# One transformer block on one core: the value product of attention regrouped, and the routing of the experts in bf16 pieces

## The diff under test

The value product of a head goes by nine rounds of four strips instead of twelve steps: strip w takes query tile w of the first half (w + 1 key tiles) and then query tile 3 - w of the second half (8 - w key tiles). The groups V0 to V3 have 3, 2, 3 and 1 rounds, and V0 moves next to V1; B1 moves behind V3, and P1 ahead of V2. A round waits for the latest exponential and diagonal that its four products need. In the division the four tiles of the second half are written in reverse.

In the expert part, VectorE no longer writes the normalized rows: it computes the negative mean times the inverse deviation, and ScalarE writes the rows. The logits are computed with a tile of tokens as weights and the 8 gate columns moving, per 512 tokens, into one bank in the order in which they are used; the copy, the four transposes and the second copy that rearranged them go. The counts, the 0/1 place tables and the token table are bf16; numbers that need more bits go in pieces (row and tile of a token, block and place), and the share of an expert as three bf16 pieces in a table product of its own, behind the first block's first product (second choices: at block 7). The computation of the shares moves behind the token table.

```diff
-VALUES = ((0, 4), (4, 6), (6, 9), (9, NS))
+TURNS = [[(0, i, kt) for kt in range(i + 1)] + [(1, 3 - i, kt) for kt in range(8 - i)] for i in range(4)]
+ROUNDS = len(TURNS[0])
+NEEDS = [max(ST.index((c, kt, max(0, kt - 4 * c) * P)) for c, i, kt in (TURNS[w][r] for w in range(4))) for r in range(ROUNDS)]
+VALUES = ((0, 3), (3, 5), (5, 8), (8, ROUNDS))
 ORDERS = (
-    "Y2 M1 O0 A0 a0 Y3 Y4 Y5 B0 V0 b0 Y6 Y7 Y8 M0 P0 V1 A1 a1 Y9 Y10 Y11 B1 V2 b1 P1 V3 N0 N1",
-    "Y2 M1 P2 O0 Y3 Y4 Y5 P3 V0 Y6 Y7 Y8 M0 P4 V1 P5 Y9 Y10 Y11 P6 V2 P7 V3 N0 N1",
-    "Y2 M1 O0 A0 a0 Y3 Y4 Y5 B0 V0 b0 Y6 Y7 Y8 M0 V1 A1 a1 Y9 Y10 Y11 B1 V2 b1 V3 N0 N1",
-    "Y2 M1 O0 Y3 Y4 Y5 V0 Y6 Y7 Y8 M0 V1 Y9 Y10 Y11 V2 V3 N0 N1",
+    "Y2 M1 O0 A0 a0 Y3 Y4 Y5 B0 b0 Y6 Y7 Y8 M0 P0 V0 V1 A1 a1 Y9 Y10 Y11 P1 V2 V3 B1 b1 N0 N1",
+    "Y2 M1 P2 O0 Y3 Y4 Y5 P3 Y6 Y7 Y8 M0 P4 V0 V1 P5 Y9 Y10 Y11 P6 V2 P7 V3 N0 N1",
+    "Y2 M1 O0 A0 a0 Y3 Y4 Y5 B0 b0 Y6 Y7 Y8 M0 V0 V1 A1 a1 Y9 Y10 Y11 V2 V3 B1 b1 N0 N1",
+    "Y2 M1 O0 Y3 Y4 Y5 Y6 Y7 Y8 M0 V0 V1 Y9 Y10 Y11 V2 V3 N0 N1",
 )
...
-                    for u in range(*VALUES[v]):
-                        c, kt, lo = ST[u]
-                        pe.wait_ge(exp_done, h * NS + u + 1)
-                        if u in DIAGONAL:
-                            pe.wait_ge(causal, h * ND + DIAGONAL.index(u) + 1)
-                        for i in range(lo // P, 4):
-                            last = pe.matmul(acc[32 * i:32 * i + 32, c * P:(c + 1) * P], vst[:, n % 2, kt, j, :],
-                                             prob[:, u, i * P:(i + 1) * P], start=(kt == 0), stop=(kt == 4 * c + i))
+                    for r in range(*VALUES[v]):
+                        pe.wait_ge(exp_done, h * NS + NEEDS[r] + 1)
+                        pe.wait_ge(causal, h * ND + sum(u <= NEEDS[r] for u in DIAGONAL))
+                        for w in range(4):
+                            c, i, kt = TURNS[w][r]
+                            last = pe.matmul(acc[32 * w:32 * w + 32, c * P:(c + 1) * P], vst[:, n % 2, kt, j, :],
+                                             prob[:, c * 4 + kt, i * P:(i + 1) * P], start=(kt == 0), stop=(kt == 4 * c + i))
...
-                    for c in range(DC):
-                        for n in range(NW):
-                            last = pe.matmul(ps[6][32 * n:32 * n + 32, :], gw[:, c, :], yT[:, c, n * W:(n + 1) * W],
+                    for t in range(4 * n, 4 * n + 4):
+                        for c in range(DC):
+                            last = pe.matmul(ps[2][:, t * E:(t + 1) * E], yT[:, c, t * P:(t + 1) * P], gw[:, c, :],
                                              start=(c == 0), stop=(c == DC - 1))
...
-                    pe.matmul(out, before, f[:], start=True, stop=False)
+                    pe.matmul(out, before[:], f[:], start=True, stop=False)
                     for s in range(1, TT):
-                        pe.matmul(out[:, s:TT, :], ones, f[:, 0:TT - s, :], start=False, stop=(s == TT - 1))
+                        pe.matmul(out[:, s:TT, :], ones[:], f[:, 0:TT - s, :], start=False, stop=(s == TT - 1))
...
+                def share_table(c, out):
+                    pe.wait_ge(wtab_ready, c + 1)
+                    for t in range(TT):
+                        last = pe.matmul(out[:, 0:3 * K_BLOCKS], place_hot[c][:, t, :], wtab[:, t].rearrange("p c b -> p (c b)"),
+                                         start=(t == 0), stop=(t == TT - 1))
+                    last.then_inc(wtab_ps, 1)
...
+                        if i == 0:
+                            share_table(0, ps[4])
...
+                        pe.wait_ge(res_ready, 5)
+                        share_table(1, ps[6][:, D:2 * D])
...
+                def normalized(n):
+                    act.wait_ge(norm_ready, n + 1)
+                    if n == 0:
+                        act.wait_ge(at_turned, NW * DC)
+                    for t in range(4 * n, 4 * n + 4):
+                        act.activation(xn[:, t, :], h[:, t, :], ACT.Identity, scale=rstd[:, t:t + 1],
+                                       bias=nmr[:, t:t + 1]).then_inc(xn_ready, 1)
...
-                    for t in tiles:
-                        dve.tensor_scalar(xn[:, t, :], h[:, t, :], mv[:, t, 0:1], rstd[:, t:t + 1],
-                                          ALU.subtract, ALU.mult).then_inc(xn_ready, 1)
+                    dve.scalar_tensor_tensor(out=nmr[:, 4 * n:4 * n + 4], in0=mv[:, 4 * n:4 * n + 4, 0], scalar=-1.0,
+                                             in1=rstd[:, 4 * n:4 * n + 4], op0=ALU.mult, op1=ALU.mult).then_inc(norm_ready, 1)
...
-        place_hot = [attT[:, c, :].rearrange("p (t s) -> p t s", s=P) for c in range(2)]
-        tab = sb("tab", [P, TT, 4, K_BLOCKS])
+        place_hot = [attT[:, c, :].rearrange("p (t s) -> p t s", s=P).bitcast(BF16)[:, :, 0:P] for c in range(2)]
+        tab = sb("tab", [P, TT, 5, K_BLOCKS], BF16)
+        wtab = sb("wtab", [P, TT, 3, K_BLOCKS], BF16)
```

More of the change, by code:

```diff
@@ L852, in divide @@
                     dve.wait_ge(rcp_ready, h + 1)
-                    dst = att[:, b * BT:(b + 1) * BT, (g * J + j) * CON:(g * J + j + 1) * CON]
-                    dve.tensor_tensor(dst, o[:, :, 0:CON], rcp[:].rearrange("p (t a) -> p t a", a=1).to_broadcast([P, BT, CON]),
-                                      ALU.mult).then_inc(att_ready, 1)
+                    cols = slice((g * J + j) * CON, (g * J + j + 1) * CON)
+                    over = rcp[:].rearrange("p (t a) -> p t a", a=1)
+                    dve.tensor_tensor(att[:, b * BT:b * BT + 4, cols], o[:, 0:4, 0:CON], over[:, 0:4].to_broadcast([P, 4, CON]), ALU.mult)
+                    dve.tensor_tensor(att[:, b * BT + 4:(b + 1) * BT, cols][:, ::-1], o[:, 4:8, 0:CON],
+                                      over[:, 4:8].to_broadcast([P, 4, CON]), ALU.mult).then_inc(att_ready, 1)
                 for t in range(BT):
@@ L910, in experts @@
         yT = attT
-        gw = sb("gw", [P, DC, 32])
+        nmr = sb("nmr", [P, TT])
+        gw = sb("gw", [P, DC, E])
         lgs = sb("lgs", [P, W])
@@ L920, in experts @@
         cb, rb = att[:, 4:4 + C_RING, :], att[:, 4 + C_RING:4 + C_RING + R_RING, :]
-        place_hot = [attT[:, c, :].rearrange("p (t s) -> p t s", s=P) for c in range(2)]
-        tab = sb("tab", [P, TT, 4, K_BLOCKS])
-        R = {n: sb("r_" + n, [P, TT, E]) for n in ("lg", "ex", "p", "eq", "cd", "f1", "f2", "p2")}
+        place_hot = [attT[:, c, :].rearrange("p (t s) -> p t s", s=P).bitcast(BF16)[:, :, 0:P] for c in range(2)]
+        tab = sb("tab", [P, TT, 5, K_BLOCKS], BF16)
+        wtab = sb("wtab", [P, TT, 3, K_BLOCKS], BF16)
+        R = {n: sb("r_" + n, [P, TT, E]) for n in ("lg", "ex", "p", "eq", "cd", "p2")}
+        F12 = [sb(f"f{c}", [P, TT, E], BF16) for c in range(2)]
+        PRES = [sb(f"pres{c}", [P, E], BF16) for c in range(2)]
+        IN = [sb(f"in{c}", [P, TT], BF16) for c in range(2)]
+        parts = [sb(f"part{i}", [P, TT], BF16) for i in range(3)]
+        rest = sb("rest", [P, TT])
+        places = sb("places", [P, P], BF16)
+        ones = sb("ones", [P, P], BF16)
+        before = sb("before", [P, P], BF16)
+        tok = sb("tok", [P, K_BLOCKS])
+        rowno = sb("rowno", [P, 1])
+        tileno = sb("tileno", [P, TT])
         S = {n: sb("s_" + n, [P, TT]) for n in ("mx", "sum", "r", "m1", "m2", "c", "w1", "w2", "t", "q",
-                                                "pos0", "pos1", "blk0", "blk1", "in0", "in1")}
+                                                "pos0", "pos1", "blk0", "blk1")}
         M = {n: sb("m_" + n, [P, E, E]) for n in ("sim", "ms", "eq", "cd", "map", "id", "t", "lt")}
-        V = {n: sb("v_" + n, [P, E]) for n in ("pres0", "pres1", "prim", "neg", "bs", "c", "go", "stay", "to", "tot",
+        V = {n: sb("v_" + n, [P, E]) for n in ("prim", "neg", "bs", "c", "go", "stay", "to", "tot",
                                                "nb0", "nb1", "first0", "first1", "end0", "end1")}
@@ L937, in experts @@
         sidx = sb("sidx", [P, K_BLOCKS], mybir.dt.uint32)
-        ones, before, places = (k["mask_qk"][:, i * P:(i + 1) * P] for i in range(3))
+        places_f, before_f, ones_f = (k["mask_qk"][:, i * P:(i + 1) * P] for i in range(3))
         iot = sb("iot", [P, E])
@@ L941, in experts @@
         blocks = sb("blocks", [P, K_BLOCKS])
-        token = sb("token", [P, TT])
         nowhere = sb("nowhere", [P, 2])
-        F12, WT = (R["f1"], R["f2"]), (S["w1"], S["w2"])
+        WT = (S["w1"], S["w2"])
         rows_y = nc.dram_tensor("rows_y", (B * T, 2 * D), F32, kind="Internal").ap()
@@ L957, in experts @@
          blk_turned, yh_ready, up_ps, sg_ready, hm_ready, hm_turned, hmh_ready, dn_ps, res_ready,
-         fin_ready, sum_ready, dve_step, const2, pool_step, gw_zero, gw_ready, lg_raw, lg_taken, prim_ready) = (sem(n) for n in (
+         fin_ready, sum_ready, dve_step, const2, pool_step, gw_ready, share_ready, bf_ready, norm_ready, wtab_ready, wtab_ps) = (sem(n) for n in (
```

(107 more changed lines are left out.)

55 lines of the change are left out of this document (26 added, 29 removed).

## What the kernel has to compute

```python
# x: (2, 1, 1024, 256) f32; 16 heads of 16 + 32 (rope) columns; E = 8 experts, K = 2, F = 256
h = tok(x)                                   # token weighting, h keeps the shape of x
y = layernorm(h)
# attention: q, k of 48 columns per head, v of 16, causal
scores = einsum('bhqd,bhkd->bhqk', q, k) * scale
attn = softmax(where(causal, scores, -inf))
h = h + einsum('bhqk,bhkd->bhqd', attn, v) @ W_o
# experts
x = layernorm(h)
probs = softmax(x @ gate_weight.T)           # (2048, 8)
top_w, top_i = top_k(probs, 2); top_w /= sum(top_w)
# experts that are nobody's first choice may be replaced by a similar one (expert_map)
g, u = split(x @ gate_up_proj.T)             # per expert
y_e = (silu(g) * u) @ down_proj.T
h = h + sum over a token's two experts of weight * y_e
```

## Where the time went without the edit

| what | value |
|---|---|
| time, median of 3 runs (lowest to highest) | 838.65 us (836.39 to 839.08) |
| the profiled execution's own time | 838.19 us |
| its span in the profile | 836.4 us |
| busy: TensorE / VectorE / ScalarE / GpSimd | 740.5 / 458.4 / 360.3 / 307.9 us |
| value product (L632), TensorE busy | 106.6 us, 2304 records |

### One profiled run, no edit

The page is one execution under the profiler, slowest core; times in us unless marked ns, Lnnn a source line. Parts: engine busy times, 40 slices in busy tenths (PEclk is TensorE's granted clock), DMA queues, the critical chain, the costliest instruction groups (busy, mean ns, idle before and its releaser), DMA issues. The chain is left out here.

```text
span 836.4 us, 19090 instructions
## 1 busy us (share of the span) xinstructions
PE 740.5 (89%) x6704; PEld 563.4 (67%) x6704; DVE 458.4 (55%) x1387; ACT 360.3 (43%) x894; POOL 307.9 (37%) x659
## 2 busy tenths in 40 slices
PE   6296799999999999999999999999985699999990
PEld 3265578778777777777777777777773546666660
DVE  0936464774764765765765765777375542113341
ACT  1224055555554554554555555554432043443320
POOL 0200027327326326426416416512200174316774
PEclk9587589999999999999999999999996689999996
DMA  8100000000000000000000000000095076423331
GB/s 264 23 1 1 0 2 2 1 3 1 3 2 2 2 2 2 2 2 2 2 2 2 2 2 2 2 2 3 3 332 185 13 214 181 132 91 110 109 90 33
DMA packets 27641, 38.20 MB, mean 46 GB/s; under 512 B 7611, under 2 KB 20032, under 8 KB 27552
## 3 DMA queue, kind: packets, MB, share of 16 engines
q0 software_dynamic: 5888, 17.18, 7.3%
q1 hardware_dynamic: 17440, 15.61, 5.9%
q10 hardware_dynamic: 4224, 4.19, 1.4%
HBM read 27.67 MB, written 10.22 MB: 45 GB/s over the span
## 5 line engine op out<-in xcount | busy, mean ns | idle before, releaser
L726 ACT ACTIVATE prob<-sc 128x512 f32<-128x512 f32 (+3 forms) x384 | 176.0, 490 | 138.6 <-PE sc L594 126.3
L759 POOL TENSOR_SCALAR_AFFINE_SELECT prob<-prob 128x128 f32<-128x128 f32 x256 | 71.2, 295 | 267.1 <-ACT prob L726 265.0
L803 DVE CUSTOM_DVE_ANT_0 mxp<-mxp,mask_qk 128x512 f32<-128x512 f32 (+3 forms) x256 | 121.3, 513 | 54.8 <-PE mxp L573 54.4
L569 PE MATMUL mxp<-khi,qhi 48*128 48x512 f32 (+3 forms) x384 | 146.8, 382 | 3.1 <-DVE qlo L791 1.5
L590 PE MATMUL sc<-qhi,khi 50*128 50x512 f32 (+3 forms) x384 | 145.3, 378 | 1.9 <-DVE qhi L834 1.7
L573 PE MATMUL mxp<-khi,qlo 48*128 48x512 f32 (+3 forms) x384 | 134.3, 350 | 0.0
L571 PE MATMUL mxp<-klo,qhi 48*128 48x512 f32 (+3 forms) x384 | 134.1, 349 | 0.0
L592 PE MATMUL sc<-qlo,khi 48*128 48x512 f32 (+3 forms) x384 | 132.9, 346 | 0.0
L594 PE MATMUL sc<-qhi,klo 48*128 48x512 f32 (+3 forms) x384 | 132.3, 345 | 0.0
L806 DVE TENSOR_REDUCE pmax<-mxp 128x1 f32<-128x512 f32 x128 | 85.7, 686 | 39.1 <-PE mxp L573 38.8
L632 PE MATMUL acc<-prob,vst 128*32 128x128 f32 x2304 | 106.6, 277 | 0.0
(11 more groups left out here) (229 smaller groups left out, 1318.7 us busy)
## 6 DMA issues: line engine op xcount, KB each, us to landing
gu<-in_guT SPq DMA_DIRECT2D x8, 512.0 KB, 7.4
rows_r<-att SPq DMA_DIRECT2D x23, 128.0 KB, 2.6
xT<-in_xT SPq DMA_DIRECT2D x4, 512.0 KB, 7.6
xin<-in_x SPq DMA_DIRECT2D x4, 512.0 KB, 10.4
dn<-in_dnT SPq DMA_DIRECT2D x8, 256.0 KB, 8.1
rows_y<-att ACTq DMA_DIRECT2D x4, 512.0 KB, 5.8
rows_y<-h ACTq DMA_DIRECT2D x4, 512.0 KB, 6.9
yb<-rows_y,gidx POOLq DMA_INDIRECT x46, 4.0
```

The costliest lines, as they stand in the source:

```text
L569: pe.matmul(out, qhi[own, r, q], khi[own, r, keys], start=True, stop=False)
L726: act.activation(prob[:, u, lo:W], sc[u % BANKS][:, lo:W], ACT.Exp, scale=SCALE).then_inc(exp_done, 1)
L759: pool.affine_select(out=block, in_=block, compare_op=ALU.is_ge, fill=0.0, base=0, pattern=[[1, P]], channel_multiplier=-1).then_inc(causa ...
L803: dve.tensor_tensor_reduce(out=chunk, in0=chunk, in1=mask_qk[:, W - w:W], scale=1.0, scalar=LOWEST, op0=ALU.add, op1=ALU.max, accum_out=ro ...
```

## Timing with the edit

New time over old: 0.964, so faster.

The changed kernel takes 808.73 us (median of 4 runs, 805.75 to 808.94) against 838.15 us (836.39 to 839.08): the ratio is 0.964, with a 95% interval of 0.962 to 0.967, so it is 29.4 us faster. The profiled execution took 805.75 us and its span is 804.0 us. One execution of a later variant, the kernel without blanking, was slow (804.12 us) and is left out of that variant's time.

A forecast was written before the change was run, and what follows sets the result against it. TensorE limits attention; behind it the chain runs through VectorE and waits on TensorE. Attention 25, the logits stage 6 and the count and table waits 9 sum to 40 us less: 799 us, between 785 and 813.

The forecast's parts named there:

- TensorE bounds attention, and a step costs the same whether one strip or four are in it: Attention: TensorE busy 96.3 of 100 us; the value product costs 0.215 us a step, by steps and not by products.
- Nine rounds for twelve steps save 20.6 us: Attention's value product: three fewer steps of 0.215 us save 0.65 us a head, 20.6 us over 32 heads.
- the joined groups: Attention: V0 joined to V1 saves a changeover, estimated at 0.1 us a head, 3 us.
- a vanished wait: Attention: the 0.99 us wait ahead of the second projection, in about seven heads, should mostly go: 5 us.
- the stall of the last rounds: Attention, 16 heads with no projection behind Y11: last rounds wait for the last diagonal, about 0.25 us each, costing 4 us.
- the 1.3 us at which the forecast saw the kernel end slower: Attention: combined waits stalling TensorE over 1.3 us a head would end slower, about 842 us; chance of slower 0.03.
- The stage up to the logits gives 6 us: Behind attention: normalization goes to ScalarE and most of the 7.67 us ahead of the logits shrinks; 6 us taken.
- The waits for the counts and the token table go, 9 us: Router: waits of 2.90 and 4.03 us go, share and map work moves behind the gather's start: 9 us.
- In the expert blocks the cheaper second table and the added share tables are even: Expert blocks: the cheaper second table and the added share tables were taken as even.

## Afterwards

### Why the kernel became faster, and by less than forecast

The main cause of the 29.4 us is attention, where nine rounds in a new order of the groups replace twelve steps: with this part of the change alone the kernel took 820.98 us, 2.1% (about 17 us) less than before. Nearly all the rest is the routing in bf16: between the first reduction of the logits and the first list of tokens the changed kernel takes 15.5 us where it took 24.7, and with every bf16 tile set back to float32 it took 830.07 us, 21 us more. The forecast, 40 us less (799 us, between 785 and 813), had the direction and the places, and its range holds the measured 808.73 us. Two of its terms failed, by 5 and 7 us, and a third, a part of the first, was sized too small.

Heads come in four kinds, by the four lines of ORDERS: with two projections and keys and queries to turn; with six projections; with keys and queries to turn alone; with neither. A head's time is read between the turned outputs of successive heads.

*TensorE bounds attention, and a step costs the same whether one strip or four are in it.* Right. A full round costs 0.215 us in the changed kernel (five rounds 1.30 us, four 1.08 us), as a step did. In the kernel before, three steps with 12 products (24 records) and three with 6 (12 records) took the same time:

```profile
460.14 0.86 PE L632 MATMUL acc<-prob,vst 128*32 128x128 f32 x24
...
462.16 0.86 PE L632 MATMUL acc<-prob,vst 128*32 128x128 f32 x12
```

The Trainium skill states in "TensorEngine Tiling (Array Packing)", section "Tiling Modes", that different tiles of the array can load weights and multiply in parallel. The trace agrees, with that 0.86 us for 6 products or 12.

*Nine rounds for twelve steps save 20.6 us, and with the joined groups and a vanished wait attention gives 25 us.* This is the first step that failed. Attention took 496.1 us after 515.4, so 19.3 us less, and 18.6 to 21.0 us less in four more runs with the same attention code. The wait of 0.99 us ahead of a projection did go, in all seven heads. The term that was mis-sized is the stall of the last rounds, counted at 0.25 us in the 16 heads without a projection behind the last score step, 4 us in all. It is larger there, 0.32 and 0.43 us (the last four rounds take 1.40 and 1.51 us instead of 1.08), and it is in the heads with six projections too, where the forecast had none. There GpSimd first finishes the rotary work of a projection, until 256.4 us in the head shown here, and only then blanks the last three diagonals:

```profile
255.54 0.46 POOL L491 TENSOR_TENSOR qk<-roc,ros 128x128 f32<-128x128 f32 x1
...
255.96 0.45 POOL L492 TENSOR_TENSOR qk<-roc,ros 128x128 f32<-128x128 f32 x1
...
256.37 0.79 POOL L762 TENSOR_SCALAR_AFFINE_SELECT prob<-prob 128x128 f32<-128x128 f32 x3
```

TensorE waits 0.84 us for it, and this kind of head takes 18.0 us before and after: its saving of 0.65 us is gone. Without the blanking and its waits the kernel took 791.47 us; four heads took 58.9 us instead of 60.6, so the waits give back 1.7 of the 2.6 us (4 x 0.65) that four heads save. That is 0.42 us a head, far from the 1.3 us at which the forecast saw the kernel end slower than before (at 841 us by its own terms, not 842). A second price is new: with B1 in its later place there are 15 waits of 0.38 us for the row maxima, 5.7 us in all, which the order of before does not have.

*The new order of the groups is worth 8 us: 3 for the joined groups, 5 for the vanished wait.* Too small. Each round waits for the latest of its four diagonals, so the rounds need their values sooner than the steps did. With the nine rounds in the order of before, four heads took 63.1 us against 63.4 before the change and 60.6 with the new order, and the kernel took 824.64 us. In the heads with six projections the saved steps came back as waits of up to 1.24 us for GpSimd, and in those with neither the rounds took 0.64 us longer than they do without a wait. The new order gains 1.00 and 0.65 us in these two kinds. It gains 1.27 us in the first kind, mostly by the wait ahead of the projection, and loses 0.36 us in the third. Whether the order would gain as much with twelve steps, and the whole more with the third line left as it was, was not tried.

*The stage up to the logits gives 6 us.* This is the second step that failed: it gives nothing. From the last head to the first reduction of the logits the changed kernel took 40.1 us, before 36.8, and 37.2 to 38.5 us in three runs with the same products and copies up to there. (In the changed kernel's trace the clock was still at its lower level for the first 5 us or so of this stretch.) Normalization moved to an engine that is slower at it (2.08 us for 512 tokens on ScalarE, 1.38 us on VectorE) and that also has, for each 512 tokens, the copies of the turned rows to make and two transfers to issue; with it back on VectorE the kernel took 808.09 us, no difference. The logits lost four transposes and two copies but load a 128-column weight for every 8 columns of output: 3.42 us for 512 tokens at the granted clock of 0.50, where the product of before took 3.64 us for all 2,048 tokens (at 0.54). One such group stands ahead of the last turn and two behind it (6.83 us). With the logits of before in the changed kernel the path from the last normalized rows to the first reduction took 8.7 us (clock 0.60) instead of 10.7 (clock 0.50); its time, 806.52 us, is too close to 808.73 to tell. The forecast had no term for the clock, and this stage pays for it. The same group of logits took 1.85 us while the clock was at 1.00, and the whole stage has TensorE busier at a lower mean clock than before (the stage before, then changed, each from:to and length, then TensorE, weight load, VectorE, ScalarE, GpSimd, granted clock, DMA share, GB/s):

```profile
603.27:640.08 36.81, 27.37 (x150) 20.99 (x150) 20.25 (x76) 12.12 (x23) 2.27 (x15) 0.91 0.86 294
```

```profile
578.02:618.07 40.05, 37.12 (x194) 34.57 (x194) 15.74 (x68) 19.78 (x38) 2.26 (x15) 0.76 0.79 271
```

How much of the missing 6 us is the clock and how much the logits' weight loads stays open.

*The waits for the counts and the token table go, 9 us.* Right: from the first reduction to the first list 24.7 to 15.5 us, 9.2 us less. It came from bf16: with float32 and the changed order this stretch took 26.7 us at a granted clock of 0.50. The router of before, behind the changed attention and at the same clock, took 26.4 us, so moving the shares and the expert map behind the table alone did not shorten it. (In the kernel before, the mean clock of this stretch was 0.66.)

*In the expert blocks the cheaper second table and the added share tables are even.* Right: 171.6 before, 170.5 after. It holds only in bf16: with float32 the blocks took 179.0 us, 8.5 us more.

Added up over the runs with the same code (attention -20, logits +1 without the trace that began the stage at the lower clock, list -9, blocks -1), this makes 29 us.

### What to carry to other kernels

Packing the same products into fewer rounds makes each round wait for the latest of its inputs, so list for every round which producer ends last and what stands ahead of it in that producer's queue, and lay out the order together with the packing. On a path that waits for exact counts or indices, split numbers into bf16 pieces rather than multiply in float32. Before turning a product so that its result comes out in the wanted order, compare the number of weight loads: here eight output columns did not pay for a full weight load.

### What the runs showed of the hardware

The granted clock was not the same in the same code. The first maximum product of attention came at 81.9 us in the changed kernel's trace and between 85.9 and 87.9 us in the seven others. The busy time by stretch of the changed kernel (from:to and length; busy us and count of TensorE, weight load, VectorE, ScalarE, GpSimd; granted clock, DMA share, GB/s) shows a clock of 0.83 and 0.92 there, where before it was 0.72 and 0.77:

```profile
60.00:70.00 10.00, 6.10 (x35) 5.66 (x36) 5.81 (x16) 2.63 (x9) 2.01 (x2) 0.83 0.00 1
70.00:80.00 10.00, 6.24 (x48) 5.83 (x46) 8.92 (x36) 4.51 (x19) 0.00 (x0) 0.92 0.01 2
...
570.00:575.00 5.00, 5.00 (x49) 3.73 (x48) 0.00 (x0) 1.26 (x4) 0.29 (x1) 0.50 0.00 0
```

The last row is of its last head: the clock fell to its lower level (1.2 GHz) while TensorE was busy (before, from 555 to 565 us, it was at 1.00), and the last interval took 12.4 us where the other runs of this attention code took 9.2 to 10.8. A profile alone can thus be 4 to 6 us off at one end and 2 to 3 at the other, and intervals between repeated marks are the safer measure.

Float32 cost more than its passes. At a granted clock of 0.50 the fifteen shifted sums of the counts took 6.41 us in float32 and 1.03 us in bf16, a ratio of 6.2; in float32 the weight load was busy for 7.00 of the 7.00 us around them. The Trainium skill, "FP8 and Floating Point Precision", section "TensorE Precision Notes", gives four passes for true float32. The trace shows more than that here, and the measured 6.2 decides.

The place tables in bf16 were no cheaper on VectorE: two comparisons of 128x1024 took 2.48 us with every operand in bf16 (1.22 us each), as they had in float32.
